# A gated mixing layer and a box-normalised ratio, on 8 cores: other orders of squares and logarithms, low halves moved between engines, erf in pairs

## The edit

All parts are made at once. Nothing is computed otherwise but the erf polynomials, which are evaluated in pairs of coefficients (powers of t2, t2 squared, its square) instead of by Horner's rule.

- w_c is loaded ahead of the last three x of image 0, and both branch products run back to back before the group product. The zeros and ones come in two loads; the later half goes behind w_p.
- w_r2's low half is written by VectorE in norm0, w_p's by VectorE after the gated high weights; ScalarE's scaled copies are gone. Of image 0's x, load 5's low half goes to VectorE behind the gated weights, load 6's to GpSimd behind them ("low"). The shift of chunk 1 waits for load 5's and stands behind chunk 0's; chunk 2's is in the first round.
- The u chain stands at the end of the gate's work, the bias product behind fold 4 ("warm" issues nothing, WARM is 0). The place product has a bank of its own per image, and its reading ("placed") stands behind fold 0.
- In ROUND_FIRST the reads of image 1 stand one keep later, the last one, with the moments, behind keep 4.1; norm0 stands behind project 5.1, and the gate behind project 6.1.
- In ROUND_BOTH the squares ("stat") stand between the folds, vprod behind project 0.0, and project 0.1 ahead of tile 0.0.
- In the last round each chunk's Ln stands ahead of escale and its Exp behind it.

```diff
-    XG0, XM, XV, XP, XH, XA = 15, 3, 4, 6, 14, 11
+    WARM = 0
+    XG0, XM, XV, XP, XH, XA = 15, 3, 4, 6, 19, 11
...
         ROUND_READ = ("read:0 read:1 read:2 read:3 read:4 read:5 read:6 moments0 lost norm0 split:0 pads0 hidden place:0 "
-                      "shift0 gate bias",)
-        ROUND_FOLD = ("fold:0 fold:1 cols fold:2 fold:3 fold:4 fold:5",)
+                      "shift0 gate warm low",)
+        ROUND_FOLD = ("fold:0 placed:0 fold:1 cols fold:2 fold:3 fold:4 bias@-1 fold:5",)
         ROUND_FIRST = (
-            "project:0.0 keep:0.0 read:0 project:0.1 keep:0.1 read:1 project:0.2 keep:0.2 apart1 project:1.0 mean1 "
+            "project:0.0 keep:0.0 shift2 project:0.1 keep:0.1 read:0 project:0.2 keep:0.2 apart1 read:1 project:1.0 mean1 "
             "read:2 pads:0 pads:1 pads:2 store:0 keep:1.0 z:0.0 window:0 project:1.1 z:0.1 keep:1.1 z:0.2 energy:0 ssq:0 "
             "project:1.2 keep:1.2 store:1 read:3",
         ) + tuple(
             f"z:{c - 1}.0 window:{c - 1} project:{c}.0 z:{c - 1}.1 keep:{c}.0 z:{c - 1}.2 energy:{c - 1} project:{c}.1 "
             f"keep:{c}.1 project:{c}.2 keep:{c}.2 ssq:{c - 1} store:{c} read:{c + 2}" for c in range(2, 4)) + (
-            "read:6 z:3.0 window:3 project:4.0 z:3.1 keep:4.0 z:3.2 moments0 lost project:4.1 keep:4.1 project:4.2 "
+            "z:3.0 window:3 project:4.0 z:3.1 keep:4.0 z:3.2 project:4.1 keep:4.1 read:6 moments0 lost project:4.2 "
             "keep:4.2 ssq:3 store:4",
-            "project:5.0 keep:5.0 norm0 split:1 project:5.1 stat:4.0 stat:4.1 stat:4.2 keep:5.1 place:1 project:5.2 hidden "
+            "project:5.0 keep:5.0 project:5.1 norm0 split:1 stat:4.0 stat:4.1 stat:4.2 keep:5.1 project:5.2 place:1 hidden placed:1 "
             "keep:5.2 store:5 edges:0 energy:3",
-            "pads0 project:6.0 stat:5.0 keep:6.0 gate shift0 shift:2 project:6.1 keep:6.1 stat:5.1 stat:5.2 "
-            "project:6.2 stat:6.0 stat:6.1 keep:6.2 bias store:6 edges:1",
+            "pads0 project:6.0 stat:5.0 keep:6.0 stat:5.1 project:6.1 gate shift0 shift:2 stat:5.2 keep:6.1 "
+            "stat:6.0 project:6.2 keep:6.2 store:6 edges:1",
         )
         ROUND_BOTH = (
-            "staged cols fold:0 stat:6.2 fold:1 fold:2 vsum:0 fold:3 fold:4 vprod:0 rs2:0 escale:0 fold:5 z:4.0 z:4.1 z:4.2 "
-            "edge:0 clear window:4 project:0.0 keep:0.0 energy:4 escale:1 tile:0.0 project:0.1 keep:0.1 edge:1 ssq:4 "
-            "z:5.0 tile:0.1 z:5.1 z:5.2 window:5 project:0.2 keep:0.2 apart1 tile:0.2 ssq:5 edges:2",
+            "staged cols fold:0 fold:1 fold:2 stat:6.1 fold:3 stat:6.2 fold:4 vsum:0 bias@0 fold:5 z:4.0 z:4.1 z:4.2 clear window:4 "
+            "project:0.0 vprod:0 keep:0.0 rs2:0 escale:0 edge:0 escale:1 project:0.1 keep:0.1 energy:4 "
+            "tile:0.0 edge:1 ssq:4 project:0.2 keep:0.2 apart1 z:5.0 tile:0.1 z:5.1 z:5.2 window:5 tile:0.2 ssq:5 edges:2",
             "project:1.0 mean1 energy:5 z:6.0 z:6.1 z:6.2 keep:1.0 tile:1.0 window:6 pads:7 pads:8 store:7 project:1.1 "
             "keep:1.1 tile:1.1 escale:2 edge:2 energy:6 ssq:6 z:7.0 z:7.1 window:7 pads:9 project:1.2 keep:1.2 z:7.2 "
             "tile:1.2 edges:3 store:8",
             "project:6.2 keep:6.2 z:13.2 edges:8",)
         ROUND_LAST = (
             "vsum:1 tile:6.0 tile:6.1 vprod:1 rs2:1 escale:7 tile:6.2 edge:7 window:13",
-        ) + tuple(f"edges:{d + 2} escale:{d + 1} dens:{d} logs:{d} nums:{d} edge:{d + 1} ratio:{d} " +
+        ) + tuple(f"edges:{d + 2} dens:{d} logs:{d} escale:{d + 1} exps:{d} nums:{d} edge:{d + 1} ratio:{d} " +
                   {CHUNKS: "energy:13 ssq:13"}.get(d, "") for d in range(CHUNKS, 2 * CHUNKS))
         BY_DONE = ("escale", "edges", "edge")
         PADDED = (0, 1, 2, 7, 8, 9)
 
...
-        PARTED = [(wr2, wr16[:, 0, :], wr16[:, 1, :]), (wp_in, wp16[:, :, 0, :], wp16[:, :, 1, :])]
-        BY_POOL = (0, 1, 2, 4, 5, 6)
+        BY_POOL = (0, 1, 2, 4, 6)
+        LATER = (5, 6)
...
         def shifts(eng, what, c, n, i, moves, ready):
 
-            if what == "moments0" and i < 0:
-
-                eng.wait_ge(s_pf, CHUNKS)
-                eng.wait_ge(s_pl, len(BY_POOL))
-                shift(eng, 0, 1, moves, ready)
-            elif what == "shift0":
+            if what == "shift0":
 
                 eng.wait_ge(s_pad, i + 2)
+                if i < 0:
+                    eng.wait_ge(s_pf, CHUNKS)
+                    eng.wait_ge(s_pl, READS.index(1))
                 shift(eng, i + 1, 0, moves, ready)
                 if i < 0:
-                    shift(eng, 0, 2, moves, ready)
+                    eng.wait_ge(s_lat, 1)
+                    shift(eng, 0, 1, moves, ready)
+            elif what == "shift2":
+                eng.wait_ge(s_pl, len(BY_POOL))
+                shift(eng, 0, 2, moves, ready)
             elif what == "shift":
 
                 eng.wait_ge(s_pf, CHUNKS * (i + 2))
...
             load_w(wh_in, whT, s_w)
             load_w(wr1, w_r1, s_w)
+            load_w(wc[:, :, :], wcT, s_wc)
             for c in range(4, CHUNKS):
                 load_x(c)
             sp.dma_start(cst[:, :], blob).then_inc(s_const, 16)
-            sp.dma_start(one16[:, :].bitcast(f32), ones).then_inc(s_one, 16)
-            load_w(wc[:, :, :], wcT, s_wc)
+            half = at["for_x"][1]
+            sp.dma_start(one16[:, 0:half].bitcast(f32), ones[:, 0:half // 2]).then_inc(s_one, 16)
...
+            sp.dma_start(one16[:, half:].bitcast(f32), ones[:, half // 2:]).then_inc(s_one2, 16)
             load_w(wh[:, :, :], whsT, s_ws)
...
+                if what == "low":
+
+                    pool.wait_ge(s_gl, NF)
+                    low_by_pool(LATER[1])
...
+                elif what == "exps":
+
+                    r = ratio_all(c)
                     act.wait_ge(s_ln, GM + c - CHUNKS + 1)
                     nc.scalar.activation(r, r, ACT.Exp, scale=-1.0).then_inc(s_rec, 1)
...
+                        dve.wait_ge(s_whi, 1)
+                        nc.vector.scalar_tensor_tensor(wr16[:, 1, :], wr2, WS, wr16[:, 0, :], ALU.mult,
+                                                       ALU.subtract).then_inc(s_wlo, 1)
+                elif what == "hidden":
+
+                    step = chains["gelu"]
+                    if i < 0:
                         setup()
-                elif what == "hidden":
-
-                    step = chains["gelu"]
                     dve.wait_ge(s_h, i + 2)
...
+                    coef = k("erf", CQ).rearrange("p (e k s) -> p e k s", e=2, s=2)
+                    t2 = hp[:, 2:3]
+                    step(nc.vector.scalar_tensor_tensor(ef[:, :, :], coef[:, 1, :, :], t2, coef[:, 0, :, :], ALU.mult,
+                                                        ALU.add))
+                    step.then(nc.vector.tensor_tensor(hp[:, 5:6], t2, t2, ALU.mult))
+                    step(nc.vector.scalar_tensor_tensor(ef[:, 0:2, :], ef[:, 1:4:2, :], hp[:, 5:6], ef[:, 0:4:2, :],
+                                                        ALU.mult, ALU.add))
+                    step.then(nc.vector.tensor_tensor(hp[:, 6:7], hp[:, 5:6], hp[:, 5:6], ALU.mult))
+                    step.then(nc.vector.scalar_tensor_tensor(ef[:, 0, :], ef[:, 1, :], hp[:, 6:7], ef[:, 0, :],
+                                                             ALU.mult, ALU.add))
...
+                    if i < 0:
+                        dve.wait_ge(s_whi, 2)
+                        nc.vector.scalar_tensor_tensor(wp16[:, :, 1, :], wp_in, WS, wp16[:, :, 0, :], ALU.mult,
+                                                       ALU.subtract).then_inc(s_wlo, 1)
...
+                    if i < 0:
+                        dve.wait_ge(s_hi, CHUNKS)
+                        d = READS[LATER[0]]
+                        nc.vector.tensor_tensor(x_chunk(0, d, 1), x_loaded(0, LATER[0]), x_chunk(0, d, 0),
+                                                ALU.subtract).then_inc(s_lat, 1)
...
             branch(0, wh_in)
+            pe.wait_ge(s_wc, 16)
+            branch(1, wc)
...
-                        pe.wait_ge(s_wc, 16)
-                        branch(1, wc)
-
                         pe.wait_ge(s_sRc, 2)
                         for t in range(KT):
                             last = nc.tensor.matmul(hc_ps, wr1[:, t, :], bias2[:, t:t + 1], start=(t == 0),
                                                     stop=(t == KT - 1))
                         last.then_inc(s_sR, 1)
                 elif what == "place":
+                    pe.wait_ge(s_one2, 16)
                     pe.wait_ge(s_pp, c + 1)
-                    group_sum(place_ps, pp, [("place", m) for m in range(KT)]).then_inc(s_pl1, 1)
+                    group_sum(place_ps[c], pp, [("place", m) for m in range(KT)]).then_inc(s_pl1, 1)
...
-                    if c == KT:
+                    if c == KT and i:
                         pe.wait_ge(s_cv, i + 1)
 
                     wait(pe, s_fl, NF * i + max(0, c - len(fold_ps) + 1))
```

(4 more changed lines are left out.)

104 lines of the change are left out of this document (53 added, 51 removed).

## The computation

```python
# layer 0: x is (16, 56, 56, 384); gn = group norm with 32 groups, no affine part
xs  = each channel of gn(x) moved by -2..2 rows (period of 8 channels), zeros moved in
x_h = xs @ w_h + b_h;  x_w = x_h;  x_c = gn(x) @ w_c + b_c
a   = mean over pixels of (x_h + x_w + x_c)
a   = gelu_exact(a @ w_r1 + b_r1) @ w_r2 + b_r2          # (B, 3 C)
a   = softmax over the three branches, per channel
x   = x + (x_h*a[0] + x_w*a[1] + x_c*a[2]) @ w_p + b_p
# layer 1: v = gn(x)
s     = box sum of v over 5 columns
num   = box sum of s*s over 20 channels
denum = box sum over 5 columns and 20 channels of v*v, times the count of taps
x     = x + num / denum
```

## Where the time went without the edit

| stretch, us | what runs | TensorE | VectorE | ScalarE | GpSimd | DMA GB/s |
|---|---|---|---|---|---|---|
| 0 to 24 | loads of image 0 | 4.16 | 12.82 | 9.20 | 13.31 | 266 |
| 24 to 51 | moments to gates, image 0 | 9.15 | 21.68 | 11.45 | 19.48 | 153 |
| 51 to 61.3 | fold | 10.30 | 5.63 | 4.69 | 0.00 | 2 |
| 61.3 to 104 | projects of image 0 | 41.51 | 38.30 | 25.94 | 9.70 | 191 |
| 104 to 110 | the same | 2.05 | 5.97 | 3.52 | 0.00 | 204 |
| 116.2 to 137.8 | gates of image 1 | 20.94 | 13.18 | 12.45 | 9.10 | 126 |
| 137.8 to 160 | second fold | 15.99 | 14.61 | 13.01 | 4.67 | 177 |
| 160 to 228 | projects and tiles | 68.00 | 56.29 | 52.16 | 15.25 | 118 |
| 228 to 251 | the same | 23.00 | 14.87 | 15.22 | 7.09 | 154 |
| 251 to 296 | last round | 43.06 | 28.94 | 28.96 | 10.93 | 102 |
| 296 to 314 | its end | 8.77 | 6.44 | 6.38 | 1.42 | 119 |

### One profiled run, no edit

How to read it: one execution, slowest core, us unless ns; L and a number is a source line. 1 busy time by engine, 2 the same in 40 slices (tenths; PEclk the granted TensorE clock), 3 DMA queues, 4 the chain that set the end, 5 groups by cost and what they waited for, 6 DMA issues and landing times.

```text
span 314.2 us, 4064 instructions; the slowest of 8 cores (308.6 to 314.2 us)
## 1 busy us (share of the span) xinstructions
PE 253.0 (81%) x1244; PEld 132.2 (42%) x1244; DVE 224.2 (71%) x448; ACT 184.2 (59%) x324; POOL 90.9 (29%) x139
## 2 busy tenths in 40 slices
PE   0051806998999599995699999999999998999970
PEld 0041803644454245553245554545555553534430
DVE  0878598468999964783796799959676567953334
ACT  2532526427666635477546978976767687745560
POOL 3839293004330011640203441311040402224210
PEclk9999999999999969999979999999999999999997
DMA  7998621047747704434911644675446814675765
GB/s 171 301 321 216 202 79 51 0 177 209 229 149 212 217 8 149 139 90 142 290 37 43 115 157 88 192 166 172 82 95 175 189 32 72 122 140 109 123 100 151
DMA packets 29746, 44.87 MB, mean 143 GB/s; under 512 B 7258, under 2 KB 25912, under 8 KB 29725
## 3 DMA queue, kind: packets, MB, share of 16 engines
q1 hardware_dynamic: 24717, 33.65, 34.4%
q0 software_dynamic: 5008, 10.97, 19.7%
HBM read 13.69 MB, written 19.24 MB: 105 GB/s over the span
## 4 chain that ended last, share of the span: by engine, by line
PE 38%; issue 19%; DVE 14%; DMA 12%; SPq 6%; ACT 6%; POOL 4%; ACTq 0%; POOLq 0%; DVEq 0%
PE ps_md L1450 20%; DMA stg<-in_xP 5%; PE ps_md L1343 4%; PE ps_nums L1343 4%; SPq L606 4%; DMA xin<-in_xP 4%; PE ps_nums L1419 3%; DVE ef L1084 2%; DMA edge<-arena 2%; POOL edge L654 2%; SPq L660 1%; PE ps_nums L1316 1%; PE ps_nums L1349 1%; PE ps_md L1349 1%; ACT x L897 1%
## 5 line engine op out<-in xcount | busy, mean ns | idle before, releaser
L1450 PE MATMUL ps_md<-hl,w 128*128 128x448 f16 (+1 forms) x378 | 80.2, 357 | 2.5 <-DVE w L1179 2.5
L606 POOL DMA_DIRECT2D sh<-hl x84 | 40.5, 491 | 99.5 <-PE ps_md L1450 88.9
L1450 PE MATMUL ps_md<-sh,w 128*128 128x448 f16 (+3 forms) x294 | 64.2, 358 | 4.8 <-ACT x L897 4.6
L1450 PEld LDWEIGHTS ps_md<-hl,w 128*128 128x128 f16 x378 | 37.2, 99 | 38.8 <-DVE w L1179 2.9
L897 ACT ACTIVATE x<-ps_md,yb 128x448 f32<-128x448 f32 x42 | 26.4, 628 | 41.2 <-PE ps_md L1450 25.8
L1450 PEld LDWEIGHTS ps_md<-sh,w 128*128 128x128 f16 (+1 forms) x294 | 28.3, 99 | 37.2 <-ACT x L897 7.1
L1251 DVE TENSOR_TENSOR_SCAN held<-x 128x464 f32<-128x464 f32 x30 | 31.5, 1105 | 0.0
L1343 PE MATMUL ps_md<-held,arena 128*128 128x448 f32 x60 | 26.7, 553 | 2.1 <-ACT arena L940 1.0
L1343 PE MATMUL ps_nums<-held,arena 128*128 128x448 f32 x60 | 26.8, 556 | 0.4 <-DVE held L1292 0.3
L1260 DVE TENSOR_TENSOR_SCAN held<-xq 128x464 f32<-128x464 f32 x21 | 22.0, 1103 | 2.4 <-DMA out_xP<-held 2.3
L755 POOL DMA_DIRECT2D out_xP<-held x10 | 9.3, 928 | 47.0 <-DVE held L1284 24.6
(11 more groups left out here) (189 smaller groups left out, 411.4 us busy)
## 6 DMA issues: line engine op xcount, KB each, us to landing
out_xP<-x SPq DMA_DIRECT2D x13, 696.0 KB, 5.2
out_xP<-held POOLq DMA_DIRECT2D x10, 696.0 KB, 6.6
xin<-in_xP SPq DMA_DIRECT2D x9, 672.0 KB, 6.4
sh<-hl SPq DMA_DIRECT2D x84, 56.0 KB, 2.5
held<-in_xP SPq DMA_DIRECT2D x4, 672.0 KB, 13.8
out_xP<-arena POOLq DMA_DIRECT2D x3, 696.0 KB, 6.4
hl<-stg SPq DMA_DIRECT2D x3, 672.0 KB, 5.2
sh<-hl SPq DMA_DIRECT2D x56, 28.0 KB, 2.5
```

What stands on the lines that cost most here:

```text
L606: eng.dma_start(sh[row:row + EACH, SLOT[c], parts, 2:2 + CPX], hl[place:P:SHIFT_PERIOD, tiles, src_parts, a:a + CPX]).then_inc(ready[SLOT[ ...
L1450: last = nc.tensor.matmul(ps_m[m % 2][:, 0:CPX + e], w16[0:k_rows, f, wpart, n * P:(n + 1) * P], rhs, start=(t == 0), stop=(t == len(terms ...
```

## Forecast, written ahead of the run

Five stages with different limits: loads, a serial chain, VectorE in image 0's pass, dense TensorE, edge copies in the last round. Gains 10.9 + 2.5 + 2.7 = 16.1 us, less 1.0 for half clock, gave 301 us; range 297 to 309.

## Measured

New time over old: 0.9509, so faster.

The changed kernel took 300.88 us (median of 4 runs, 299.59 to 301.32) where the kernel before took 316.25 us on the same chip (315.10 to 317.12): ratio 0.9509, interval 0.9466 to 0.9552. The forecast was 301.0, in a range of 297 to 309. The profiled execution took 300.85 us; its slowest core, core 0, has a span of 298.9 us (all cores 293.4 to 298.9).

What follows compares the result with a forecast made beforehand.

Steps and rivals of the forecast that it cites:

- w_c first: Image 0's loads: w_c ahead of the last three x delays them 1.6 us; second branch product runs before the last x.
- Head: Image 0, last x to first fold product: gelu ready at 37.1 us instead of 45.5, fold at 42.1, 8.4 us earlier.
- The lock: Head: GpSimd and two-SBUF-input VectorE operations exclude each other on one port pair; products of 2.65 us would cost 0.2.
- End of the first project tile: Behind the first fold: last three products end at 57.8 us against 64.5; of 8.4 us, 6.7 are left.
- First scan: Image 1's reads: first window scan at 73.3 us against 78.71; VectorE's chain gains 5.4 us (bounds 4.0 and 6.7).
- Gates: Image 1's gates: 10.9 us earlier (bounds 6 and 11), with the group product 8.4 us earlier, at 110.7.
- the four terms named for it: Group product to logits' sum: project 5.2, two small products, gelu, placed with energy; given as 12.2 us, 12.0 after overlap.
- Second fold: Image 1's fold: vprod behind project 0.0 and project 0.1 ahead of tile 0.0 gain 2.5 us (bounds 1.4 and 3.1).
- since the first tile does not run slow twice: Second fold: some 1.5 us gained there, beside 1.4 us from shorter waits.
- Half clock: TensorE after the new short waits: 1.0 us set against the gain (bounds 0 and 3.1).
- that rival: Half clock throughout, chance 0.04: TensorE stops about 2 us per chunk, then runs 6 us at half clock; 317 to 319 us.
- Last round: Last six chunks: Ln leaves the edge-copy loop, 38.5 down to 36, priced at 2.7 us (bounds 0 and 3.2).

Runs made afterwards that it cites:

- h_wc: Changed kernel with w_c loaded again behind the x tiles, constants and ones, its branch product behind the group product: 300.23 us, ratio 0.9506.
- f_tt: Changed kernel plus one GpSimd product of two 128x1407 inputs beside the gelu's small steps: undisturbed times 301.39 and 302.70 us, ratio 0.9528.
- g_memset: Changed kernel plus two GpSimd memsets, which read no input, beside the gelu's small steps: 300.79 us, ratio 0.9483.
- e_pool: Changed kernel with the low halves of w_r2 and w_p again subtracted by GpSimd, ScalarE's scaled copies ahead of them: 302.87 us, ratio 0.9574.
- b_read: Changed kernel with image 1's last x again ahead of chunk 3's squares and norm0 ahead of project 5.1: 303.55 us, ratio 0.9589.
- d_both2: Changed kernel with vsum again ahead of fold 4, vprod ahead of fold 5, tile 0.0 ahead of project 0.1: 300.41 us, ratio 0.9472.
- a_last: Changed kernel with the last round's old order, escale ahead of densities and Ln, Exp right behind Ln: 302.82 us, ratio 0.9556.
- n_clear: Changed kernel with nearly the old second-fold order, last-round edge copies ahead of the store, GpSimd's memset held until the bands are scaled: 297.97 us, ratio 0.9433.
- after_again: The changed kernel run and profiled once more, nothing altered: 300.91 us, ratio 0.9510.

## Review

### Why the prediction was right, and where it was not

- *w_c first.* 1.6 us of delay forecast, 1.7 found (23.0 to 24.7), of which h_wc gives 1.3 back. It pays at the fold, by 1.2 us in h_wc; that nothing of this reaches the end the forecast didn't say.
- *Head.* Fold 8.4 us earlier forecast; 8.4 on the slowest cores (50.51 to 42.10), 7.3 in the median. The lock as cause is shown by f_tt, g_memset and e_pool. End of the first project tile: 6.7 forecast, 6.3 found (62.97 to 56.66, medians). First scan: 5.4 forecast, 4.6 found (76.95 to 72.31).
- *Gates.* 10.9 us forecast, from the slowest core. The slowest cores show 12.1 (133.54 to 121.45), the medians 8.6: 4.6 of the head and 4.0 of this stage, which b_read confirms. The size rested on one core whose last x and stop were later and longer than most: the group product came 9.7 us earlier on the slowest cores (119.06 to 109.40; 8.4 forecast) and 6.2 in the medians. From there to the logits' sum it takes 12.0 us, as forecast, though the four terms named for it (3.6, 1.2, 3.5, 4.4) add up to 12.7, not to 12.2: worked out rightly they would have given 10.4.
- *Second fold.* This step failed. I priced vprod behind project 0.0 and project 0.1 ahead of tile 0.0 at 2.5 us, of which some 1.5 "since the first tile does not run slow twice". It does run slow, on six of eight cores, behind a wait of 2.35 us that the new order made. The stage did shrink by 3.3 us, but d_both2 takes both moves back and is no slower. What gave the time was not tried by itself; three things differ between before and the later kernels. The memset lengthened a tensor_scalar by 0.9 to 2.0 us before and does not in the changed kernel, though it still does on five cores of d_both2. Before, TensorE waited 1.4 us for the means of layer 0 on six of the eight cores, here core 7; with project 0.2 ahead of tile 0.1, in the changed kernel and in d_both2, that wait is gone:

```profile
168.59 0.33 PE L1325 MATMUL ps_p<-mp,one 128*128 128x3 bf16 x7 [1.39 <-DVE mp L1203]
```

  And VectorE has its first low half of the second fold some 2 us earlier behind the fold's start (core 0 of before and of d_both2):

```profile
141.45 0.62 DVE L1179 SCALAR_TENSOR_TENSOR w<-ps_nums,rsw,w 128x384 f16<-128x384 f32 x1 [4.55 <-ACT w L866]
```

```profile
131.04 1.78 DVE L1204 SCALAR_TENSOR_TENSOR w<-ps_nums,rsw,w 128x384 f16<-128x384 f32 x3 [2.05 <-ACT w L871]
```

  Before, ScalarE had four squares and two keeps ahead of its first high half, in d_both2 two and two: most squares now stand ahead of the gates. The profile suggests that these three are the gain; no run shows how much each gave.
- *Half clock.* 1.0 us allowed. Hardly any is left in image 0's pass: from 54 to 104 us the granted clock is 0.97 on one core of eight, on two in the second profile, and 1.00 on the others, so that rival is dead. Behind the 2.35 us wait, on the cores where the clock fell, tile 0.0 and its successor cost 1.7 us more than the same products later (core 1: 144.57 to 148.24 against 151.29 to 153.22).
- *Last round.* 2.7 us forecast (from 38.5 to 36 us it would be 2.5); the medians give 49.0 to 46.3 and 46.8, and a_last returns 2.4 to 2.9. The slowest cores give only 1.3 (45.83 to 44.53 us from tile 6.2 to the last chunk's first ratio), as they still sat in the loop of copies. The earlier densities of the seventh chunk took away a wait of 1.1 us for Ln and got one of 0.9 for the edge product in its place.

On the slowest cores the sum reads 12.2 to the second fold (137.76 to 125.59), 1.6 behind it, 1.3 in the last round: 15.1, where the forecast had 10.9, 2.5 less 1.0, and 2.7. The mechanisms of the head, of the gates and of the last round held. But that the total came out to 0.1 us was luck: the errors of the gates and of the last round cancel, and the second fold gave its time for reasons that the forecast did not have.

### What to carry to other kernels

Look for VectorE operations that take 4 to 15 times what their twins take and end when a GpSimd operation ends; here those with two SBUF inputs suffered from GpSimd's subtractions and product, tensor_scalar even from a memset. Move the GpSimd work into a gap of VectorE, or hold it back by one semaphore: e_pool and n_clear each show 2.0 us in the stage and 1.6 to 1.7 at the end, more than the reordering of the second fold gave. Look at all cores: the same instruction can be hit on some and missed on others. Work the sum from the median of the cores as well as from the slowest, and check each reordering alone: one of them can be worth nothing while the total fits.

### What the runs showed that I had not expected

The row of 1.08 us for a 4-element step stood in the trace of the kernel before, on other cores up to 2.15, and I read over it, as I looked for the lock only beside GpSimd's subtractions.

The granted clock can be read only from where the profile has entries for it. From 24 to 42 us it reads 0.59 in after_again (core 0) and 1.00 in h_wc, which looks as if the branch product in the gap had kept the clock up. But h_wc's first 27 fold products take as long as the changed kernel's 7.03 us, and the first 16 of them follow each other every 0.32 us, the later ones every 0.16; the profile of that core has no entry for the clock before 47.6 us. TensorE of h_wc, core 0:

```profile
42.52 7.02 PE L1449 MATMUL ps_nums<-arena,xin 128*128 128x384 f16 x27 [4.18 <-DVE xin L1153]
```

So these products ran at the pace of the lower level in h_wc too, where the reading is still 1.00; its higher mean clock (0.975 to 0.993 against 0.943 to 0.965) is no gain. The same holds for the kernel before (6.52 us, at a reading of 1.00).
